# Gated cross-attention with mixture of experts: the unrolled group loops of all five engines written as hardware loops

## The chip, the cores and the metric

The kernel runs on one core of a Trainium2 chip. The metric is device time in microseconds (us): the median of three runs. Its five instruction streams are those of PE (TensorE, matrix multiplies and their weight loads), DVE (VectorE), ACT (ScalarE), POOL (GpSimd) and SP (SyncE, which here only issues DMAs). Each stream is handled in order by the engine's own sequencer; semaphores tie the streams together.

## The reference, cut to what matters

```python
x = x + tanh(g_xattn[0]) * xattn(layernorm(x), ctx_2048, ...)     # x: (4, 256, 256)
x = x + tanh(g_ffn[0])   * moe(layernorm(x), ...)                 # 64 experts, top 6 of 64

# xattn: 8 groups (g), 2 query heads each, head size d = 128
q, k, v = fp8_linear(ln(h), wq | wk | wv)        # q and k are layer-normed per head
qx      = ln(fp8_linear(ln(h), wqx))
kx, vx  = split(cond @ w_kv_x.T)                 # kx is layer-normed
core    = softmax(q  @ k.T  / sqrt(d)) @ v       # per group and head
xout    = softmax(qx @ kx.T / sqrt(d)) @ vx
out     = fp8(concat(core, xout)) @ wproj.T * scale
```

## The kernel before

The attention is worked through in eight groups g of heads, and inside each group over the four batches b of 256 tokens. One function `body(g, kind, parity)` on each of PE, DVE, ACT and POOL emits the work of one group; `kind` is "first", "mid" or "last", and `parity` selects one of the two copies of the group's transposed weights. The work is software-pipelined by hand: while batch b of a group is projected (`project`), the scores, the softmax and the transposes of batch b-1 and the output projection of batch b-2 are done, also across the border of two groups.

In one batch PE does: `project` (L1372, L1379), the transposes of the probabilities `fill_pT` (L1418), the transposes of the normed queries and keys `fill_T` (L1391, named TQ, TK and TX), the `scores` (L1409), the products with v `fill_pv` (L1427), the output projection `fill_op` (L1442), and in fixed batches a transpose of the next group's weights `fill_w` (L1337) or of the projection weights `fill_wp` (L1455). DVE does row maxima (L1035), the copies of the transposed probabilities (L1046), the low parts of split operands (L1031), norms (L1021) and rounding helpers (L1051 to L1057). ACT does exponentials (L745), squares and evacuations; POOL the softmax division (L525), powers (L517) and roundings (L532, L535).

Which instruction stands where is written out by hand. Engines meet through counting semaphores: an engine waits until a semaphore has reached a number that follows from g and b (for instance `s.n * 2 + 2`). As g is a number of Python here, all those numbers are constants of the code, and so are the addresses of the weights that SP loads (`load_w`, `load_wp`) and the columns of `rvec` that DVE copies (L1114).

Groups 1 to 6 are emitted by a Python `for` in steps of two groups, so the code of each is in the program once per group. Group 0 (kind "first") and group 7 ("last") stand ahead of and behind it. On SP groups 1 to 5 are emitted the same way, one at a time. Then follow a routing stage and 32 pairs of experts, of which 24 are already in a hardware loop `Fori` of six turns of four pairs on every engine (L1672 on PE, L1295 on DVE, L893 on ACT); the first four and the last four pairs are written out with the same instructions.

Of the kernel before, what the change touches and what calls it, by code (L numbers as in the profile page):

```python
# [5 lines left out]
def flamingo_kernel(nc: bass.Bass, t: dict, out: bass.AP):  # L6
# [12 lines left out]
    G = t["L0_xattn_wk"].shape[0] // D  # L19
# [5 lines left out]
    NTYPE = 2  # L25
    EPS = 1e-5
    E, _, I2 = t["L0_ffn_gate_up_proj"].shape
    I = I2 // 2
    SI = t["L0_ffn_shared_gate_w"].shape[0]
# [14 lines left out]
    with ctx:  # L44
# [248 lines left out]
        class Step:  # L293
# [12 lines left out]
            def fill(self, name):  # L306
                return fill(self.g, self.kind, name, self.at + LAG[name])
# [89 lines left out]
        def _(sp):  # L397
# [14 lines left out]
            def load_w(g):  # L412
                for name, n, at, off in w_srcs:
                    sp.dma_start(w_raw[:, at:at + n, :],
                                 t[name][bass.ds(g * (n * D) + off, n * D), :].rearrange("(r p) h -> p r h", p=P)
                                 ).then_inc(w_loaded, 16)

            def load_wp(g):
                for ty in range(NTYPE):
                    sp.dma_start(wp_raw[:, :, ty, :],  # L420
                                 t["L0_xattn_wproj"][:, bass.ds(g * (HPG * D) + ty * G * HPG * D, HPG * D)]
                                 .rearrange("(o p) d -> p o d", p=P)).then_inc(wp_loaded, 16)
# [29 lines left out]

            sp.wait_ge(aux_filled, fill(0, "first", "W3", 3).filled)
            load_w(2)
            for g in range(1, G - 2):
                sp.wait_ge(aux_filled, fill(g, "mid", "WP1", 2).filled)
                load_wp(g + 1)
                sp.wait_ge(aux_filled, fill(g, "mid", "W3", 3).filled)
                load_w(g + 2)
# [20 lines left out]
        def _(pool):  # L480
# [64 lines left out]
            def body(g, kind, parity):  # L545

                for b, at in steps(g, kind, parity):
                    if kind == "last" and b == NB + 1:
                        f_pow(2)
                    if s := at(2):  # L550
                        round_cat(s, 0)
                    if s := at(0):
                        rstd_of(s, 0)
                        if s.first:
                            quant_sub(1)
                    if s := at(1):
                        p_norm(s, 0)
                        p_norm(s, 1)
                    if s := at(2):
                        round_cat(s, 1)  # L560
                    if s := at(0):
                        rstd_of(s, 1)
                        if s.first:
                            quant_sub(2)
                            quant_sub(3)
                    if s := at(1):
                        p_norm(s, 2)
                        p_norm(s, 3)
                    if kind == "last" and b == NB:
                        f_pow(0)  # L570
                        f_pow(1)

                        nc.gpsimd.memset(xs[:, :, H + E:], -1.0).then_inc(fillers_ready, 1)

            body(0, "first", 0)
            for g in range(1, G - 1, 2):
                body(g, "mid", 1)
                body(g + 1, "mid", 0)
            body(G - 1, "last", 1)
# [53 lines left out]
        def _(act):  # L633
# [197 lines left out]
                        evac_fT(2)  # L831

            body(0, "first", 0)
            for g in range(1, G - 1, 2):
                body(g, "mid", 1)
                body(g + 1, "mid", 0)
            body(G - 1, "last", 1)
# [61 lines left out]
        def _(dve):  # L899
# [282 lines left out]
                        x1_norm(0)  # L1182

            body(0, "first", 0)
            for g in range(1, G - 1, 2):
                body(g, "mid", 1)
                body(g + 1, "mid", 0)
            body(G - 1, "last", 1)
# [118 lines left out]
        def _(pe):  # L1307
# [236 lines left out]
                        router_logits(2)  # L1544

            body(0, "first", 0)
            for g in range(1, G - 1, 2):
                body(g, "mid", 1)
                body(g + 1, "mid", 0)
            body(G - 1, "last", 1)  # L1550
# [148 lines left out]
```

## Time and profile before

| | |
|---|---|
| median of three runs | 825.61 us (823.88 to 825.75) |
| the profiled execution | 825.61 us |
| its span, first to last instruction | 823.8 us |
| time outside the span | 1.8 us |
| mean granted TensorE clock | 0.961 of full speed |
| PE, DVE, ACT, POOL busy | 92%, 75%, 58%, 56% of the span |
| group 0 starts on PE | 28.0 us |
| groups 1 to 6 on PE | 112.0 to 541.3 us, 71.5 or 71.6 us each |
| pairs of experts on PE | 685.3 to 818 us |

The profile has a page (busy times, forty slices of the span, DMA queues, the chain of work that ended last, the costliest groups of instructions) and answers on single lines or stretches: a timeline, busy times by stretch, instructions by line. `DVE`, `ACT` and so on are the engine's data path; a name with q (`DVEq`, `PEldq`, `SPq`) is its sequencer, where waits, register operations, branches and DMA issues run. PEld is the weight load that precedes each matrix multiply. PEclk is the granted clock of TensorE, 1.00 being 2.4 GHz and 0.50 being 1.2 GHz. Times count from the span's first instruction.

### The profile page before, as it was taken

The page shows a single profiled execution, that of the slowest core. Times are in us where ns is not written, and L with a number is a line of the kernel's source. Part 1 is how long each engine was busy: PE and PEld are TensorE (multiplying, and loading weights), DVE is VectorE, ACT ScalarE, POOL GpSimd, SP SyncE. Part 2 cuts the span into 40 slices and gives each one's busy share as a digit, 9 for nine tenths or more (in the row PEclk, how much of TensorE's full clock was granted, in tenths as well). Part 3 has the DMA queues.
Part 4 walks back from the last instruction along what each step waited for, and adds up shares of the span by engine and source line. Part 5 has one row for each costly group of instructions (what it writes and reads, how often), then busy time and mean ns, then how long its engine had stood idle before and what let it go on. Part 6 is the DMA issues. An engine that isn't in the chain of part 4 may idle for free.

```text
span 823.8 us, 16353 instructions
## 1 busy us (share of the span) xinstructions
PE 760.4 (92%) x5307; PEld 630.2 (76%) x5307; DVE 621.7 (75%) x1330; ACT 475.7 (58%) x1266; POOL 459.4 (56%) x592
## 2 busy tenths in 40 slices
PE   3649999999999999999999999999987786999996
PEld 3548888888888888888888888887874554777775
DVE  7897888788888878888888888887887692444454
ACT  3646766777767677776767777666763231222221
POOL 3455766667676666667676666766665313222220
PEclk9758999999999999999999999999998796999999
DMA  6500010010001001000100100000000013666661
GB/s 198 154 26 1 27 52 2 27 53 2 1 27 52 1 28 52 2 1 28 52 1 27 53 2 11 16 2 0 2 1 0 21 46 106 190 186 189 190 198 52
DMA packets 44738, 42.81 MB, mean 52 GB/s; under 512 B 3973, under 2 KB 43642, under 8 KB 44666
## 3 DMA queue, kind: packets, MB, share of 16 engines
q1 hardware_dynamic: 43130, 36.62, 14.9%
q0 software_dynamic: 1536, 5.28, 2.3%
q8 instruction: 39, 0.64, 0.3%
q14 instruction: 33, 0.27, 0.1%
HBM read 39.52 MB, written 2.37 MB: 51 GB/s over the span
## 4 chain that ended last, share of the span: by engine, by line
PE 84%; DVE 8%; ACT 2%; SPq 2%; issue 1%; POOL 1%; DMA 1%; DVEq 0%; POOLq 0%; ACTq 0%
PE proj_ps L1372 14%; PE aux_ps L1427 13%; PE s_ps L1409 11%; PE out_ps L1633 8%; PE aux_ps L1442 8%; PE pT_ps L1418 6%; PE aux_ps L1391 6%; PE proj_ps L1379 5%; PE work_ps L1625 3%; PE aux_ps L1337 3%; PE work_ps L1647 2%; PE work_ps L1615 1%; DVE firsts L1241 1%; DVE rank L1243 1%; PE aux_ps L1455 1%
## 5 line engine op out<-in xcount | busy, mean ns | idle before, releaser
L745 ACT ACTIVATE p_sb<-s_ps,negmax 128x256 f32<-128x256 f32 x256 | 118.6, 473 | 54.2 <-DVE negmax L1035 53.4
L525 POOL TENSOR_SCALAR p_sb<-p_sb,rsum 128x256 f32<-128x256 f32 x256 | 121.1, 489 | 51.0 <-DVE rsum L1040 49.3
L1372 PE MATMUL proj_ps<-wT,xq 128*128 128x128 f32 (+1 forms) x1024 | 136.6, 287 | 4.8 <-issue 4.6
L1372 PEld LDWEIGHTS proj_ps<-wT,xq 128*128 128x128 f32 x1024 | 125.7, 195 | 7.6 <-issue 5.4
L1046 DVE COPY pT_sb<-pT_ps 128x512 f32<-128x512 f32 x128 | 87.6, 685 | 55.2 <-PE pT_ps L1418 54.4
L1427 PE MATMUL aux_ps<-pT_sb,v_sb 128*128 128x512 f32 x256 | 122.4, 600 | 2.7 <-DVE pT_sb L1046 2.7
L1409 PE MATMUL s_ps<-kT,qT 128*128 128x256 f32 x768 | 117.3, 296 | 7.1 <-DVE kT L1031 6.8
L532 POOL TENSOR_TENSOR y_bf<-y_bf,mg_bf 128x512 bf16<-128x512 bf16 x64 | 86.2, 1347 | 65.1 <-DVE mg_bf L1057 65.1
L1409 PEld LDWEIGHTS s_ps<-kT,qT 128*128 128x128 f32 x768 | 99.2, 193 | 10.8 <-DVE kT L1031 7.2
L702 ACT ACTIVATE sq<-proj_ps 128x768 f32<-128x768 f32 x64 | 52.0, 812 | 82.0 <-PE proj_ps L1379 82.0
L517 POOL TENSOR_TENSOR rstd<-var,minus_half 128x6 f32<-128x6 f32 x64 | 85.8, 1340 | 5.5 <-POOL var L513 0.4
L535 POOL TENSOR_TENSOR catq<-y_bf,mg_bf 128x512 fp32r<-128x512 bf16 x64 | 84.8, 1325 | 5.0
L1035 DVE TENSOR_REDUCE negmax<-s_ps 128x2 f32<-128x512 f32 x128 | 85.2, 680 | 2.0 <-PE s_ps L1409 1.8
L758 ACT ACTIVATE y_bf<-aux_ps,smooth_g 128x256 bf16<-128x256 f32 x128 | 54.0, 478 | 37.8 <-issue 37.3
L1633 PE MATMUL out_ps<-eo,onehot 128*128 128x256 f32 x512 | 73.3, 295 | 0.6 <-ACT eo L869 0.6
L1442 PE MATMUL aux_ps<-wpT,catq 128*128 128x256 f32 x512 | 68.9, 289 | 4.7 <-POOL catq L535 4.7
L1633 PEld LDWEIGHTS out_ps<-eo,onehot 128*128 128x128 f32 x512 | 65.4, 191 | 9.9 <-issue 8.6
L1418 PE MATMUL pT_ps<-ident,p_sb 128*128 128x128 f32 x512 | 71.8, 273 | 0.5 <-POOL p_sb L525 0.5
L1391 PEld LDWEIGHTS aux_ps<-ident,qk_tok 128*128 128x128 f32 x384 | 42.5, 142 | 37.9 <-DVE qk_tok L1021 32.0
L1427 PEld LDWEIGHTS aux_ps<-pT_sb,v_sb 128*128 128x128 f32 x256 | 44.7, 193 | 34.9 <-issue 34.9
L623 POOL DMA_INDIRECT gx<-rows_dram,idx_cur x32 | 32.5, 1017 | 66.0 <-DVE w_slot L1257 56.1
L1442 PEld LDWEIGHTS aux_ps<-wpT,catq 128*128 128x128 f32 x512 | 65.0, 195 | 5.5 <-issue 5.0
(163 smaller groups left out, 1386.5 us busy)
## 6 DMA issues: line engine op xcount, KB each, us to landing
w_up<-in_L_ffn_gate_up_proj SPq DMA_DIRECT2D x32, 384.0 KB, 3.5
w_down<-in_L_ffn_down_proj SPq DMA_DIRECT2D x32, 192.0 KB, 3.4
wp_raw<-in_L_xattn_wproj SPq DMA_DIRECT2D x16, 256.0 KB, 2.9
w_raw<-in_L_xattn_wq SPq DMA_DIRECT2D x8, 256.0 KB, 2.6
w_raw<-in_L_xattn_wqx SPq DMA_DIRECT2D x8, 256.0 KB, 3.6
w_raw<-in_L_xattn_w_kv_x SPq DMA_DIRECT2D x16, 128.0 KB, 3.5
rows_dram<-xs SPq DMA_DIRECT2D x1, 1288.0 KB
x_sb<-in_x SPq DMA_DIRECT2D x4, 256.0 KB, 3.4
```

What stands on the lines that cost most here:

```text
L517: nc.gpsimd.tensor_tensor(rstd[:, tt, :], var6[:, tt, :], minus_half[:, 0:6], ALU.pow).then_inc(rstd_ready, 1)
L525: ins = nc.gpsimd.tensor_scalar(p_sb[:, r, st, :], p_sb[:, r, st, :], rsum[:, r, st:st + 1], 1.0, ALU.mult, ALU.mult)
L532: nc.gpsimd.tensor_tensor(yc_bf[:, ty, :], yc_bf[:, ty, :], mg_bf[:, ty, :], ALU.add).then_inc(catq_ready, 1)
L745: ins = nc.scalar.activation(p_sb[:, r, st, :], s_ps[:, r % 2, st, :], ACT.Exp, bias=negmax[:, r, st:st + 1], accum_out=psum_row[:, r, st: ...
L1046: nc.vector.tensor_copy(pT_sb[:, r // 2, r % 2, :, :], pT_ps[:, r % 2, :, :]).then_inc(pT_ready, 1)
L1372: nc.tensor.matmul(dst, xq[:, s.b, ty, c, tt * P:(tt + 1) * P], wT[:, s.gpar, part, c, bank * 512 + at:bank * 512 + at + width], start=(c ...
L1391: ins = nc.tensor.transpose(aux_ps[:, f.bank, a * SEQ + tt * P:a * SEQ + (tt + 1) * P], qk_tok[:, tt, blk * D:(blk + 1) * D], ident[:, :])
L1409: ins = nc.tensor.matmul(s_ps[:, k % 2, st, :], qT[:, a, ty, h, st * P:(st + 1) * P], kT[:, b, ty, :], start=(i == 0), stop=(i == 2))
L1418: ins = nc.tensor.transpose(pT_ps[:, r % 2, tt, st * P:(st + 1) * P], p_sb[:, r, st, tt * P:(tt + 1) * P], ident[:, :])
L1427: ins = nc.tensor.matmul(aux_ps[:, f.bank, :], v_sb[:, s.b, tt, ty, :], pT_sb[:, ty, :, tt, :], start=(tt == 0), stop=(tt == TPB - 1))
L1442: ins = nc.tensor.matmul(aux_ps[:, f.bank, tt * H:(tt + 1) * H], catq[:, s.par, blk, tt * P:(tt + 1) * P], wpT[:, part, blk, :], start=(bl ...
L1633: ins = nc.tensor.matmul(out_ps[:, n, :], onehot[:, u % 2, n * P:(n + 1) * P], eo[:, part, :], start=False, stop=False, skip_group_check=True)
```

## The change

The five Python loops over the middle groups become hardware loops. PE, DVE, ACT and POOL take three turns of two groups; SP takes five turns of one group. The loop variable g is then a register, so every number that depends on it (semaphore targets, DMA addresses, the column of `rvec`) is computed by register instructions in the loop body, and each turn but the last ends in a branch back. Nothing else changes: groups 0 and 7, all tiles and the order of the engines' work stay.

```diff
             load_w(2)
-            for g in range(1, G - 2):
+            with sp.Fori(1, G - 2) as g:
                 sp.wait_ge(aux_filled, fill(g, "mid", "WP1", 2).filled)
                 load_wp(g + 1)
...
             body(0, "first", 0)
-            for g in range(1, G - 1, 2):
+            with pool.Fori(1, G - 1, 2) as g:
                 body(g, "mid", 1)
                 body(g + 1, "mid", 0)
             body(G - 1, "last", 1)
...
-            for g in range(1, G - 1, 2):
+            with act.Fori(1, G - 1, 2) as g:
...
-            for g in range(1, G - 1, 2):
+            with dve.Fori(1, G - 1, 2) as g:
...
-            for g in range(1, G - 1, 2):
+            with pe.Fori(1, G - 1, 2) as g:
```

The two places below show what this does to the streams. ISA and REGISTER_ALU are register instructions (one ISA row may do several additions or products), and x4 is a run of four alike.

On PE, at the end of batch 3 of the loop's second group, where the turn ends. Before, the instructions of the next group follow at once:

```order
L1442 MATMUL aux_ps<-wpT,catq 128x256 x16
L1427 MATMUL aux_ps<-pT_sb,v_sb 128x512 x2
L1391 MATMUL aux_ps<-ident,qk_tok 128x128 x4
L1418 MATMUL pT_ps<-ident,p_sb 128x128 x4
L1391 MATMUL aux_ps<-ident,qk_tok 128x128 x4
L1372 MATMUL proj_ps<-wT,xq 128x256 x4
```

Now:

```order
L1442 MATMUL aux_ps<-wpT,catq 128x256 x16
L1427 MATMUL aux_ps<-pT_sb,v_sb 128x512 x2
L1386 REGISTER_ALU
L365 REGISTER_ALU
L1391 MATMUL aux_ps<-ident,qk_tok 128x128 x4
L1414 REGISTER_ALU
L1418 MATMUL pT_ps<-ident,p_sb 128x128 x4
L1391 MATMUL aux_ps<-ident,qk_tok 128x128 x4
L1547 REGISTER_ALU
L1547 COMPARE_AND_BRANCH
L1372 MATMUL proj_ps<-wT,xq 128x256 x4
```

The matrix multiplies are the same; register instructions stand between them, and the branch stands ahead of the next projection. (The last row is that of group 7, which is reached when the branch is not taken; a taken branch goes to the loop's head, whose projection has two ISA rows ahead of it.)

On DVE, at the start of a turn: `smooth_g` is the copy of L1114, `ss` the sum of squares, `negmax` the row maxima of the scores, `qk_tok` the normed queries and keys. Before, behind the copy of the probabilities that ends a group:

```order
L1046 COPY pT_sb<-pT_ps 128x512
L1114 COPY smooth_g<-rvec 128x2 x2
L1012 TENSOR_REDUCE ss<-sq 128x6
L1035 TENSOR_REDUCE negmax<-s_ps 128x2 x2
L1031 TENSOR_TENSOR qT<-qk_f,qT 128x512
L1040 RECIPROCAL rsum<-psum_row 128x2
L1021 TENSOR_TENSOR qk_tok<-proj_ps,rstd 128x768
```

Now, at the loop's head (the first row is the entry from group 0):

```order
L1185 UNCONDITIONAL_BRANCH
L1185 ISA
L1114 COPY smooth_g<-rvec 128x2
L1114 ISA
L1114 COPY smooth_g<-rvec 128x2
L1011 ISA
L1012 TENSOR_REDUCE ss<-sq 128x6
L1034 ISA
L1035 TENSOR_REDUCE negmax<-s_ps 128x2
L1034 REGISTER_ALU
L1035 TENSOR_REDUCE negmax<-s_ps 128x2
L1031 TENSOR_TENSOR qT<-qk_f,qT 128x512
```

The same seven operations stand in the same order, with a register instruction ahead of most of them. Over one turn the loop body holds 26 ISA and 77 REGISTER_ALU on PE among 976 matrix multiplies of the code, 26 and 133 on DVE among 236 operations, 20 and 115 on ACT among 208, 22 and 57 on POOL among 128.

## Rows read from the trace of the kernel before

**Rows 1.** The page: busy time, share of the span, instructions of PE.

```profile
PE 760.4 (92%) x5307; PEld 630.2 (76%) x5307; DVE 621.7 (75%) x1330; ACT 475.7 (58%) x1266; POOL 459.4 (56%) x592
```

**Rows 2.** By stretch: length, busy (x) of PE, PEld, DVE, ACT, POOL; PEclk; DMA share; GB/s.

```profile
112.00:541.30 429.30, 429.30 (x3099) 368.47 (x3098) 355.35 (x709) 306.92 (x817) 293.00 (x384) 1.00 0.07 21
255.10:326.60 71.50, 71.50 (x518) 61.38 (x517) 59.30 (x119) 51.12 (x137) 48.83 (x64) 1.00 0.08 23
```

**Rows 3.** The page's DMA queues that load code: packets, MB, share of 16 engines.

```profile
q8 instruction: 39, 0.64, 0.3%
q14 instruction: 33, 0.27, 0.1%
```

**Rows 4.** The same queues in the stretch 200 to 343 us (two groups).

```profile
q8 instruction: 9, 0.15, 0.5%
q14 instruction: 7, 0.06, 0.1%
```

**Rows 5.** All DMA queues in the stretch 722 to 796 us (expert pairs in the loop).

```profile
q1 hardware_dynamic: 13942, 11.18, 50.5%
q0 software_dynamic: 885, 3.08, 14.8%
```

**Rows 6.** PE's branch of the existing loop: ns min/median/max, first and last start.

```profile
L1672 PEldq COMPARE_BRANCH  x6: 76/210/247, 719.4 to 798.8; - x6
```

**Rows 7.** Timeline of PE: start, length; L1615 opens a pair of experts.

```profile
779.91 0.44 PE L1615 MATMUL work_ps<-ident,gx 128*128 128x128 f32 x2
783.88 0.44 PE L1615 MATMUL work_ps<-ident,gx 128*128 128x128 f32 x2
...
803.71 0.44 PE L1615 MATMUL work_ps<-ident,gx 128*128 128x128 f32 x2
807.68 0.44 PE L1615 MATMUL work_ps<-ident,gx 128*128 128x128 f32 x2
```

**Rows 8.** Sequencer instructions recorded under line 365: ns min/median/max.

```profile
L365 PEldq EVENT_SEMAPHORE  x590: 51/51/4908, 22.9 to 813.4; - x197
...
L365 PEldq ALU_OP  x18: 32/32/42, 707.4 to 794.8; - x18
...
L365 DVEq ALU_OP  x6: 40/40/40, 707.1 to 786.4; - x6
```

**Rows 9.** Timeline at the border of groups 2 and 3, several engines.

```profile
254.75 0.63 PE L1391 MATMUL aux_ps<-ident,qk_tok 128*128 128x128 f32 x4
255.13 2.09 PE L1372 MATMUL proj_ps<-wT,xq 128*128 128x256 f32 x16
...
258.45 0.68 DVE L1046 COPY pT_sb<-pT_ps 128x512 f32<-128x512 f32 x1
259.05 0.59 DVE L1114 COPY smooth_g<-rvec 128x2 f32<-128x2 f32 x2
...
261.12 0.47 ACT L745 ACTIVATE p_sb<-s_ps,negmax 128x256 f32<-128x256 f32 x1 [0.70 <-DVE negmax L1035]
...
262.35 0.96 DVE L1021 TENSOR_TENSOR qk_tok<-proj_ps,rstd 128x768 f32<-128x768 f32 x1
...
262.53 0.96 PE L1409 MATMUL s_ps<-kT,qT 128*128 128x256 f32 x6
...
263.36 0.39 PE L1372 MATMUL proj_ps<-wT,xq 128*128 128x256 f32 x1
```

**Rows 10.** Timeline of SP and PE there: last weight load issued, its first use.

```profile
251.61 0.93 SPq L414 DMA_DIRECT2D w_raw<-in_L_xattn_w_kv_x  x2
...
261.84 0.83 PE L1337 MATMUL aux_ps<-center,w_raw 128*128 128x128 f32 x6
```

**Rows 11.** Timeline of PE after group 7's idle, then the stretch behind it.

```profile
615.08 2.21 PE L1409 MATMUL s_ps<-kT,qT 128*128 128x256 f32 x12 [2.31 <-DVE kT L1031]
...
616.00:619.40 3.40, 3.40 (x10) 2.09 (x9) 3.30 (x10) 0.77 (x3) 0.05 (x1) 0.50 0.00 0
```

**Rows 12.** The page's DMA issues: count, KB each, median us to landing.

```profile
p_sb<-in_ctx SPq DMA_DIRECT2D x1, 1024.0 KB, 5.8
...
out<-x_sb SPq DMA_DIRECT2D x4, 256.0 KB, 2.1
```

## The prediction, as it was put on record

> **What bounds the kernel now.** I read the busy times of the page first: PE is busy 92% of the span [rows 1]. Then the busy times by stretch, since a share over the span mixes stages. Over groups 1 to 6, the part that the change touches, PE is busy 429.30 of 429.30 us at full clock, and one group takes 71.5 us in which DVE is busy 59.3, ACT 51.1 and POOL 48.8 us [rows 2]. So PE sets the pace there, and any time in which PE stands still, or in which another engine makes it stand still, is added in full. DVE is the next: it has 12.2 us free in a group, 3.0 in each of the four batches. The change removes no operation of an engine. It can only act through the sequencers: the branches, the register instructions, and the way in which code reaches them. So the views that matter are the queues that load code, the records of the loop that the kernel already has, and the timeline at the border of two groups.
>
> **The branches and the code.** Queue q8 brought 39 packets with 0.64 MB, 16.4 KB each, and q14 33 packets of 8.2 KB [rows 3]. q8 is PE's: PE has 5307 matrix multiplies and as many weight loads [rows 1], less the 5 x 248 that the expert loop repeats, and with the 590 waits of line 365 [rows 8] that makes some 9,960 in the program; 0.64 MB over them is 64 bytes for each. So PE's code is loaded about once, piece by piece, while it runs. In 143 us, two groups, q8 brought 9 packets, 0.15 MB, and q14 7 packets for the other engines together [rows 4]. That is what one turn of the new loop needs too, and a little more for the register instructions. In the existing loop, between 722 and 796 us, neither queue moved anything [rows 5], though four branches back were taken there: its body, 248 matrix instructions and 25 others on PE, is 17 KB, about one packet. So a body of one packet is kept. Whether a body of nine packets is kept, no row shows.
>
> If it is not kept, each taken branch finds its target gone and the engine waits for a packet. Such a wait is not in this trace. From below it costs nothing (the code is kept, or is fetched ahead of the branch); it is not a gain. From above it costs the longest landing of a load, 5.8 us for 1 MB [rows 12]. I take the shortest landing, 2.1 us [rows 12], since a packet is small, plus the time that a packet holds its DMA engine: 0.3% of 16 x 823.8 us over 39 packets is 1.0 us on q8, and 0.1% over 33 is 0.4 us on q14 [rows 3]. That makes 3.1 us for PE and 2.5 us for the others. There are two taken branches on each of the four compute engines (three turns), at PE's borders near 255 and 398 us.
>
> What lies beside what: PE reaches its branch when the four transposes of TK have been handed over, and the projection follows them 0.4 us later [rows 9]. This head start of 0.4 us about covers the branch itself, 0.21 us [rows 6], and the two register instructions at the loop's head, so PE stands still for about 3.1 us. ACT ends its turn at about the same point and its 2.5 us run beside PE's 3.1; nothing is added. POOL ends its turn in a stretch with idle time (PE's output projection asks for its result some 9 us later), nothing is added. DVE is the exception. Its last operation of a turn is the copy of probabilities that PE transposes only after the new turn's first projection (258.45 us), so its wait comes after PE's. DVE goes on to its next operation at 259.05, 0.6 us after the start of the copy [rows 9]; with 2.5 us from the copy's start it goes on 1.9 us late, with the branch 2.0. From there the chain is tight: the row maxima release the exponentials, for which ACT sat idle 0.70 us, and these release PE's next scores at 262.53 [rows 9]. So DVE's 2.0 us reach PE. A border costs 3.1 + 2.0 = 5.1 us, two cost 10.2 us. The third time the branch is not taken and the code runs straight on.
>
> The Trainium skill has a rule on this (Runtime: NRT & Kernel Launch, section Instruction fetch mechanics): code is prefetched in order only, and a taken branch whose target is outside the window that is held makes the engine fetch the target page first; it gives 128 KiB as the window of PE and 32 KiB for most engines. By that page PE's body of about 2290 instructions does not fit in 2048, while DVE's 436 would fit in 512, so that only PE's wait would stay and the sum below would be 4.0 us less. The trace agrees with the rule as far as the one-packet loop goes [rows 5]. The number above does not use it.
>
> **Clock.** After an idle stretch of 2.31 us PE ran at 0.50 for 3.4 us [rows 11], which takes up to 1.7 us. The same could follow a 3.1 us stop. From below it is nothing: PE is busy throughout on both sides. I take nothing and keep 2 x 1.7 = 3.4 us for the range.
>
> **The register instructions.** A turn adds 103 on PE, 159 on DVE, 135 on ACT and 79 on POOL, less the pure waits that they take with them. They run on the sequencer, beside the data path, 32 ns each on PE and 40 ns on DVE [rows 8]. From below they cost nothing: in the existing loop a pair takes 3.97 us, and so does a pair of the last four, which are written out with constants [rows 7]. Even with the branch in between no time is lost. From above: they are exposed where PE waits directly for DVE and DVE has short operations. That is so at PE's second projection: DVE's norm starts at 262.35 and takes 0.96 us, and PE's projection starts at 263.36, 0.05 us after it [rows 9]. Between the border and this norm DVE works without a gap through seven operations, ahead of most of which there is now a register instruction. At 0.04 to 0.1 us for each of five to seven that would be 0.2 to 0.5 us in a batch, and 24 batches (three turns of eight) give 5 to 12 us. As most DVE operations last over 0.6 us and hide what stands behind them, I take 0.15 us, 3.6 us in all, and keep 0 and 12 for the range.
>
> **SP.** Its loads get register addresses. The last load for the next group is issued by 252.54 and first used at 261.84 [rows 10]; even at 5.8 us to land [rows 12] there are 3.5 us of cover, against some tenths for the register instructions. Nothing is added. SP's body is 17 instructions, less than the loop that is kept.
>
> **Sum.** The profiled execution took 825.61 us (span 823.8 and 1.8 outside), which is also the median. 825.6 + 10.2 + 3.6 = 839.4 us, 1.7% slower.
>
> **The rivals.**
> *A, only PE waits for code.* DVE's and ACT's code together is under seven packets in two groups [rows 4], so their bodies may be kept while PE's nine packets are not. Then 2 x 3.1 + 3.6 = 9.8: 835.4 us.
> *B, the code is kept, or fetched ahead.* The loop that stands shows it for one packet [rows 5]. Then what stays is the register part, 0 to 3.6 us, and the branches, at most 2 x 0.2: 826 to 829.6, middle 828.
> *C, the waits for constants become slow.* If the register instructions cost the upper bound of 12 us on DVE's chain, with the code waits and the clock: 825.6 + 10.2 + 12 + 3.4 = 851 us. Against it stands the pair of 3.97 us [rows 7].
> *D, faster.* Today's nine packets in two groups [rows 4] could each hold PE up for a moment; if the loop's code were kept, this would go. Its place is every packet of turns two and three, 18 in all, its price at most the pitch of a short hold. As PE has no idle time in 429.30 us [rows 2] it must hide in the records' overlap; at 0.2 us each it is 3.6 us: 822 us. It wins only if the code is kept and the register instructions cost under 1 us.
>
> **How the numbers follow.** Forecast (both PE and DVE wait for code) 0.45: 839.4, by itself 832 to 848. A 0.25: 835. B 0.16: 828. C 0.09: 851. D 0.05: 822. The range 828 to 849 leaves out D, most of C and the lower half of B, about 0.2. A measurement of this kernel can tell about 0.3%, 2.5 us, from no change: slower means over 828.1, faster under 823.1. The forecast, A and C are slower, and a third of B: 0.84. The rest of B is the same, 0.11, and D is faster, 0.05.
>
> **What would show it.** In the changed profile: PE's stretch of groups 1 to 6 longer than 429.3 us by 13.8; in the page PE's idle time up by about that; in the timeline two stops of PE of 3 us, at the first projection behind each taken branch (near 255 and 402 us), and a second stop near 4 us later at the third scores, released by DVE's maxima; between them a period of 71.5 plus 0.6 us for a group. q8 would still bring 39 packets or more: a count near 21 would mean that the code is kept, and B or D. If the time is added evenly and the borders show nothing, it is C. I would be wrong in the main step if the branches at the borders are followed by PE's projection within 0.5 us.

## The result, and the profile after

| | before | after |
|---|---|---|
| median, us | 825.68 (823.88 to 828.07) | 848.59 (847.05 to 850.7) |
| the profiled execution | 825.61 | 847.05 |
| its span | 823.8 | 845.5 |

The ratio is 1.0276 with a 95% interval of 1.0245 to 1.0309: the loops cost 2.8%, some 23 us (21.4 between the two profiled executions). Forecast were 839.4 us and a range of 828 to 849. The sign holds, the time was missed by 9 us, and the median lies inside the range by 0.4 us only.

From the page of the changed kernel, the lines that answer to [rows 1] and [rows 3]:

```profile
PE 767.8 (91%) x5307; PEld 635.1 (75%) x5307; DVE 624.1 (74%) x1330; ACT 475.0 (56%) x1266; POOL 458.4 (54%) x592
...
q8 instruction: 44, 0.72, 0.4%
q14 instruction: 43, 0.35, 0.1%
```

The operations are the same in number. PE was busy 7.4 us longer than in [rows 1] while the span grew by 21.7, so the loss is not idle time alone: the same work also took longer. The code queues brought 44 and 43 packets, where [rows 3] has 39 and 33: with the code of four groups gone from the program, more of it was loaded.

By stretch, one row for each group from 1 to 6 behind one for all six; the columns are those of [rows 2]:

```profile
111.50:563.00 451.50, 439.55 (x3097) 376.38 (x3096) 357.58 (x709) 306.48 (x816) 291.79 (x384) 0.98 0.07 20
111.50:183.30 71.80, 71.59 (x517) 61.39 (x517) 59.48 (x119) 50.99 (x136) 48.77 (x64) 1.00 0.08 23
183.30:259.20 75.90, 72.22 (x519) 61.49 (x517) 61.72 (x123) 52.28 (x140) 50.76 (x66) 1.00 0.08 23
259.20:339.10 79.90, 78.03 (x516) 67.53 (x517) 57.67 (x114) 49.95 (x135) 46.33 (x63) 0.92 0.07 21
339.10:415.00 75.90, 72.24 (x518) 61.47 (x516) 61.57 (x123) 52.21 (x139) 50.82 (x66) 1.00 0.08 23
415.00:490.70 75.70, 73.46 (x516) 63.02 (x517) 57.63 (x114) 50.02 (x135) 46.27 (x63) 0.98 0.07 22
490.70:563.00 72.30, 72.00 (x518) 61.48 (x516) 59.51 (x119) 51.02 (x137) 48.84 (x64) 1.00 0.03 9
```

The six groups take 451.5 us instead of 429.3, 22.2 more, which is the whole loss (the rest of the program took half a microsecond less). In [rows 2] PE had no idle time here and a group took 71.55; now it is busy for 439.55 us, 10.25 more, and idle for 11.95. Three patterns stand in these rows. Groups 2 and 4 end at a taken branch and hold 3.68 and 3.66 us of idle time of PE. Groups 3 and 5 begin behind one: they hold 1.87 and 2.24 us of idle time, and PE's own work is longer, 78.03 and 73.46 us, at a granted clock of 0.92 and 0.98. Groups 1 and 6, which meet no taken branch, are 0.25 and 0.75 us too long.

The branches themselves, in the answers on the loop lines of PE, DVE and ACT (ns min/median/max, first and last start):

```profile
L1547 PEldq COMPARE_BRANCH  x3: 83/3338/3473, 255.4 to 562.7; - x3
...
L1185 DVEq COMPARE_BRANCH  x3: 55/63/63, 265.2 to 566.4; - x3
...
L834 ACTq COMPARE_BRANCH  x3: 40/45/45, 255.9 to 563.2; - x3
```

On PE the wait for code is inside the branch's record: 3.34 and 3.47 us where it is taken, 83 ns where it is not. The branch of the one-packet loop in [rows 6] took 210 ns. On DVE and ACT the record is short and the wait comes behind it, as idle time that the profile gives to "issue". The timeline at the first border (compare [rows 9]; idle time before an operation and its releaser in brackets):

```profile
255.26 0.63 PE L1391 MATMUL aux_ps<-ident,qk_tok 128*128 128x128 f32 x4
...
258.69 1.02 ACT L728 ACTIVATE qk_f<-aux_ps,vec 128x256 f32<-128x256 f32 x2 [2.24 <-issue]
...
259.19 3.75 PE L1372 MATMUL proj_ps<-wT,xq 128*128 128x256 f32 x16 [3.30 <-issue]
...
265.12 0.69 DVE L1046 COPY pT_sb<-pT_ps 128x512 f32<-128x512 f32 x1 [3.94 <-PE pT_ps L1418]
...
268.17 0.30 DVE L1114 COPY smooth_g<-rvec 128x2 f32 x2 [2.37 <-issue]
...
269.31 1.28 DVE L1035 TENSOR_REDUCE negmax<-s_ps 128x2 f32<-128x512 f32 x2
...
270.11 0.47 ACT L745 ACTIVATE p_sb<-s_ps,negmax 128x256 f32<-128x256 f32 x1 [2.63 <-DVE negmax L1035]
...
271.43 0.97 PE L1409 MATMUL s_ps<-kT,qT 128*128 128x256 f32 x6 [1.62 <-DVE qT L1031]
...
272.45 1.95 PE L1372 MATMUL proj_ps<-wT,xq 128*128 128x256 f32 x8
```

PE hands over the transposes of TK and stands still for 3.30 us. ACT waits 2.24 us at the same time and is done first. DVE goes on to L1114 3.05 us behind the start of its copy, where [rows 9] has 0.60. Maxima, exponentials and the low part of the queries are late with it, and PE stands still again, 1.62 us, ahead of the third scores. Then look at the lengths: the same projection of sixteen multiplies that took 2.09 us in [rows 9] takes 3.75, and eight of them at 272.45 take 1.95. PE is at half clock there. Three stretches of this kernel, same columns as above, the clock ahead of the DMA share and GB/s:

```profile
258.90:265.70 6.80, 6.51 (x31) 6.54 (x31) 1.28 (x2) 2.25 (x4) 0.94 (x1) 0.50 0.02 4
...
272.50:279.30 6.80, 6.80 (x32) 6.80 (x33) 3.48 (x9) 2.92 (x10) 3.27 (x4) 0.50 0.01 2
...
415.90:419.30 3.40, 3.40 (x18) 3.40 (x18) 0.69 (x1) 0.43 (x1) 0.00 (x0) 0.50 0.00 0
```

That is 17 us at 1.2 GHz, one stretch behind each of the two stops at the first border and one behind the first stop at the second. In the kernel before PEclk was 1.00 over all six groups [rows 2].

So the 22.2 us divide as follows. The stops at PE's branches, with the idle time around them, are 3.68 + 3.66 = 7.3 (3.30 and 3.43 in the timeline). The second stops, which DVE causes, are 1.87 + 2.24 = 4.1 on the same count (1.62 and 1.92 in the timeline; groups without a border hold 0.21 and 0.30 us of idle time too). Groups 3 and 5 are 8.35 and 4.15 us too long; less their idle time, and less 0.25 each for what group 1 shows of register work, 6.2 + 1.7 = 7.9 is the clock. What stays is 2.9 for the register instructions: 0.25 in each of groups 1, 3 and 5, and 0.67, 0.69 and 0.75 in groups 2, 4 and 6 (lengths less stops less 71.55).

### The profile page after: what moved, and what is told of

Same layout as the page of the kernel before. It is cut to its first block, busy times and chain, and to the rows that moved or that the text cites. A ratio compares the mean times of both kernels' runs of the same rounds, so it can differ in the third digit from the quotient of the medians.

```text
span 845.5 us, 17655 instructions
## 1 busy us (share of the span) xinstructions
PE 767.8 (91%) x5307; PEld 635.1 (75%) x5307; DVE 624.1 (74%) x1330; ACT 475.0 (56%) x1266; POOL 458.4 (54%) x592
## 4 chain that ended last, share of the span: by engine, by line
PE 77%; DVE 9%; issue 5%; POOL 3%; ACT 3%; SPq 1%; DMA 1%; DVEq 0%; POOLq 0%; ACTq 0%
PE proj_ps L1372 13%; PE aux_ps L1427 11%; PE s_ps L1409 10%; PE out_ps L1633 8%; PE aux_ps L1442 8%; PE pT_ps L1418 6%; PE aux_ps L1391 5%; PE proj_ps L1379 5%; PE work_ps L1625 3%; PE work_ps L1647 2%; PE aux_ps L1337 2%; PE work_ps L1615 1%; DVE firsts L1241 1%; POOL rstd L517 1%; DVE rank L1243 1%
## 5 line engine op out<-in xcount | busy, mean ns | idle before, releaser
L1372 PE MATMUL proj_ps<-wT,xq 128*128 128x128 f32 (+1 forms) x1024 | 140.0, 292 | 11.8 <-issue 11.7
L1372 PEld LDWEIGHTS proj_ps<-wT,xq 128*128 128x128 f32 x1024 | 129.2, 200 | 15.2 <-issue 12.8
L1427 PE MATMUL aux_ps<-pT_sb,v_sb 128*128 128x512 f32 x256 | 122.5, 601 | 2.7 <-DVE pT_sb L1046 2.7
L1427 PEld LDWEIGHTS aux_ps<-pT_sb,v_sb 128*128 128x128 f32 x256 | 44.7, 193 | 34.9 <-issue 34.9
```

The source lines that it names most:

```text
L1372: nc.tensor.matmul(dst, xq[:, s.b, ty, c, tt * P:(tt + 1) * P], wT[:, s.gpar, part, c, bank * 512 + at:bank * 512 + at + width], start=(c ...
L1427: ins = nc.tensor.matmul(aux_ps[:, f.bank, :], v_sb[:, s.b, tt, ty, :], pT_sb[:, ty, :, tt, :], start=(tt == 0), stop=(tt == TPB - 1))
```

## The experiments

My theory: each engine whose loop body is not held loads it anew at a taken branch; PE's and DVE's waits reach the end of the kernel one after the other, and PE's clock falls behind such stops. The rivals: only PE waits for code; the register instructions or the branch itself are what costs; PE's clock is a consequence of something else. The times compared were measured beside each other.

**One engine's loop alone, or all but one.** The change is kept on the named engines and undone on the others. On PE alone:

```diff
             body(0, "first", 0)
-            for g in range(1, G - 1, 2):
+            with pe.Fori(1, G - 1, 2) as g:
                 body(g, "mid", 1)
                 body(g + 1, "mid", 0)
```

> The kernel before with only PE's loop as a hardware loop; DVE, ACT, POOL and SP stay unrolled. Theory (each engine waits for its own code at a taken branch, PE's and DVE's waits add up, and each long stop costs clock behind it): PE's two branches last 3.3 to 3.5 us as in the changed kernel, PE's register instructions cost under 1 us, the half clock behind each stop 1.7 to 3.4 us: 825.7 + 7.0 + 5 + 0.7 = 838.4 us, and no second stop ahead of the third scores. Rival (the time goes mainly through the chain of the other engines, PE's stop would be covered): under 830 us.

Measured 838.95 us (835.22 to 840.46) against 826.72 (823.67 to 827.39) of before: ratio 1.0142, 1.0104 to 1.0180, as the theory had it. The branches took 3.6 and 3.9 us. Groups 1 to 3 by stretch:

```profile
112.40:183.70 71.30, 71.09 (x516) 61.25 (x516) 58.68 (x119) 50.78 (x136) 48.71 (x64) 1.00 0.08 24
183.70:259.10 75.40, 71.66 (x519) 61.44 (x517) 62.21 (x124) 53.39 (x141) 51.04 (x66) 0.99 0.08 23
259.10:333.30 74.20, 73.96 (x516) 64.12 (x517) 56.38 (x113) 48.82 (x132) 46.37 (x63) 0.96 0.08 23
```

The stop is there (3.74 us idle), and the second stop is not: group 3 has 0.24 us of idle time. It is 2.6 us too long by its clock of 0.96. Groups 1 and 6, with PE's register instructions in them and no taken branch, take 71.3 and 71.6 us, no longer than before, so PE's cost nothing. The second stop in the changed kernel is therefore not PE's doing.

The opposite, the change on all engines but PE:

> DVE, ACT, POOL and SP as hardware loops, PE unrolled. Theory: PE has no stop of its own; ACT and DVE each wait for code, 2.3 and 2.8 us, and as no stop of PE covers ACT's, PE meets both, at its first scores (behind ACT's kT) and at its third scores (behind DVE's maxima), though partly the second in the shadow of the first: 3 to 4.5 us at each of two borders, 2 us of register instructions on DVE's chain, no or one half-clock stretch: 825.7 + 7.5 + 2 = 835 us, 831 to 839. Rival (the waits of the others are hidden in their idle time): 828 us.

Measured 838.48 us (834.27 to 838.55), ratio 1.0129 (1.0093 to 1.0165), at the upper edge of what was expected: as much as PE's loop alone. A group without a border and one with, then the timeline at the first border:

```profile
183.80:256.10 72.30, 71.94 (x520) 61.38 (x517) 59.56 (x119) 51.06 (x137) 48.86 (x64) 1.00 0.08 24
256.10:331.80 75.70, 72.24 (x519) 61.41 (x517) 58.94 (x119) 50.93 (x137) 48.68 (x64) 1.00 0.07 23
```

```profile
258.94 1.02 ACT L728 ACTIVATE qk_f<-aux_ps,vec 128x256 f32<-128x256 f32 x2 [2.04 <-issue]
...
260.74 0.69 DVE L1031 TENSOR_TENSOR kT<-qk_f,kT 128x512 fp32r<-128x512 f32 x1 [2.77 <-ACT kT L739]
...
261.48 1.70 PE L1409 MATMUL s_ps<-kT,qT 128*128 128x256 f32 x12 [1.69 <-DVE kT L1031]
...
264.07 0.30 DVE L1114 COPY smooth_g<-rvec 128x2 f32 x2 [2.04 <-issue]
...
267.19 0.95 PE L1409 MATMUL s_ps<-kT,qT 128*128 128x256 f32 x6 [1.51 <-DVE qT L1031]
```

PE's stop is gone, and with it the cover over ACT's wait. ACT's 2.04 us now reach PE through the keys (1.69 us), and DVE's reach it as before (1.51 us). There is no half clock here, although PE stopped twice. A group costs 0.4 to 0.8 us over 71.55 without a border, which is the register part with PE's instructions absent. So it lies with the other engines.

On DVE alone:

> Only DVE's loop as a hardware loop. Theory: at each border DVE goes on 2.8 us after its last copy began instead of 0.6, PE's third scores come 1.6 to 2.2 us late as in the changed kernel, and the register instructions on DVE's chain carry most of the 1.0 us per turn that the first turn of the changed kernel shows: 825.7 + 4.0 + 2.5 = 832 us. Rival (DVE's wait is only late because PE's stop went before it): 828 us.

Measured 836.99 us (835.61 to 837.53), ratio 1.0123 (1.0097 to 1.0150). This decides against the rival above (828 us), by which DVE's wait is late only behind PE's stop, and against rival A of the prediction, by which DVE's code is kept. Timeline at the first border, and the stretch behind it:

```profile
261.89 0.30 DVE L1114 COPY smooth_g<-rvec 128x2 f32 x2 [2.25 <-issue]
...
265.01 0.95 PE L1409 MATMUL s_ps<-kT,qT 128*128 128x256 f32 x6 [1.73 <-DVE qT L1031]
```

```profile
266.10:272.90 6.80, 6.80 (x32) 6.80 (x33) 3.41 (x10) 2.91 (x10) 3.29 (x5) 0.50 0.00 0
```

DVE waits 2.25 us, PE 1.73, and 6.8 us at half clock follow. That clock is what the expected 832 had left out: group 3 was 5.4 us too long, group 5, with a stop of 1.68 us and full clock, 2.3. Groups 1, 2, 4 and 6 took 71.7, 72.1, 72.1 and 72.1 us, nearly the register part of the whole change: most of it is DVE's.

On ACT, POOL and SP:

> Only ACT's, POOL's and SP's loops as hardware loops. Theory: ACT waits about 2.3 us for code at each border; in the changed kernel that ran beside PE's stop, here it does not, and PE's first scores wait for kT, which ACT delivers 2 us late: 825.7 + 4 + 1 = 830.7 us. Rival (ACT's wait is hidden in its own idle time, as the prediction had it for the changed kernel): 826.5 us.

Measured 831.89 us (831.05 to 834.32), ratio 1.0070 (1.0047 to 1.0094). And on POOL and SP alone, to see whose these 5 us are:

> Only POOL and SP have the loop; PE, DVE and ACT are written out. The prediction put their share at nothing, since POOL ends its turn beside idle time and SP's loads have 3.5 us of cover. Theory: 825 to 828 us, within 0.3% of before, and the 5 us of the kernel with ACT, POOL and SP looped are ACT's. Rival (POOL's wait for code reaches PE by the rounded results of the output projection): 2 to 4 us over before, 828 to 831.

Measured 826.58 us (823.84 to 828.11) against 825.91, ratio 1.0001 (0.9985 to 1.0016). POOL's and SP's loops cost nothing. q14 in the page of this kernel:

```profile
q14 instruction: 30, 0.25, 0.1%
```

That is three packets fewer than [rows 3], with POOL's turns in the program once instead of three times: POOL's body was kept. POOL takes its branch at 254.3 us, and between 252 and 268 us q14 brings no packet. With ACT's loop added it is 37 packets in all, two of them between 252 and 268 us; with DVE's loop alone it is 39, two of them between 257 and 268 us, about DVE's branch at 258.9. So these two bodies were loaded anew. POOL's next operation starts at 256.8 us, when DVE releases it, so even a wait of some 2 us for code would have been hidden. The 5.2 us are ACT's, by difference: ACT's loop was not run alone. ACT's wait reaches PE in the timeline of the kernel with ACT, POOL and SP:

```profile
257.76 1.02 ACT L728 ACTIVATE qk_f<-aux_ps,vec 128x256 f32<-128x256 f32 x2 [2.19 <-issue]
...
259.56 0.69 DVE L1031 TENSOR_TENSOR kT<-qk_f,kT 128x512 fp32r<-128x512 f32 x1 [3.00 <-ACT kT L739]
...
260.30 1.89 PE L1409 MATMUL s_ps<-kT,qT 128*128 128x256 f32 x12 [1.84 <-DVE kT L1031]
```

Half clock follows here too, while PE does the products with v (L1427):

```profile
261.70:265.10 3.40, 3.40 (x7) 1.64 (x6) 3.11 (x7) 1.93 (x8) 2.56 (x5) 0.51 0.00 0
```

The prediction called ACT's wait hidden beside PE's. In the changed kernel it is. It was cover, not slack: alone it costs. PE's loop alone costs 12.2 us and DVE's 10.3; their sum of 22.5 is nearly the 22.9 of the whole change, in which ACT's stop lies beneath PE's.

**Is it the stops that halve the clock?** No kernel tests this by itself; the profiled executions, one of each kernel, show the following. In groups 1 to 6 of the kernels that do the whole computation, half clock stands nowhere but at a stop of PE of over 1.5 us. All ten stops of 3.3 to 4.1 us had 3.4 or 6.8 us of it behind them: two in the changed kernel, two with PE's loop alone, and six in the shorter loops of 2030 and 1774 instructions that follow below. With PE's loop alone PEclk is 0.50 from 258.3 to 265.1 us, and PE, after 3.58 us of standing still, starts again only at 259.13, so the slow multiplies are not what makes the stop. Of ten shorter stops in those kernels, 1.5 to 1.9 us, three had it behind them. What decides for the shorter ones stays open.

**How much code PE keeps.** Three kernels with the loop on PE alone and ever less work in it, so a smaller body. They leave out parts of the computation, and their times show nothing but the branches. The first, which leaves out the low part of the projection:

```diff
+                parts = 1 if s.kind == "mid" else 2
...
-                        for part in range(2):
+                        for part in range(parts):
                             nc.tensor.matmul(dst, xq[:, s.b, ty, c, tt * P:(tt + 1) * P],
```

> As the run with only PE in a hardware loop, but the body is shorter: in the middle groups the projection leaves out its low part (8 of 16 multiplies of L1372), so the output is another. By its count the body has about 2030 instructions of 64 bytes, 7.9 code packets of 16.4 KB, against 2286 (8.9 packets) before. Theory (PE keeps a fixed amount of code, somewhere under 8.9 packets; a body that fits is not loaded again): if it keeps 8 and more, the two taken branches last 0.2 us and q8 brings 14 to 16 packets less; if it keeps 7 or less, they last 3.3 us. Rival (any body of several packets is loaded again): 3.3 us. Open between the two; this run brackets the size.

> As before, and in the middle groups also the third term of the scores and the two correction terms of L1379 are left out: about 1774 instructions, 6.9 packets. Theory: the branches last 0.2 us, q8 brings some 13 packets fewer than with every turn loaded. Rival (any body of several packets is loaded again): 3.3 us each.

> As before, and in the middle groups one of the scores' three terms alone and the output projection's high part alone are kept: about 1518 instructions, 5.9 packets. Theory: 0.2 us. Rival: 3.3 us each; if even this body is loaded again, the size kept is far below the body, or nothing behind a branch is kept beyond a packet or two.

The three took 825.22, 826.35 and 807.72 us, one run each, and owe much of that to the work left out. What counts are the branches. The answers for the second and the third kernel:

```profile
L1549 PEldq COMPARE_BRANCH  x3: 83/4026/4099, 250.9 to 539.4; - x3
```

```profile
L1550 PEldq COMPARE_BRANCH  x3: 76/213/247, 248.3 to 520.6; - x3
```

With 2030 and 1774 instructions in the body (7.9 and 6.9 packets) a taken branch takes 3.4 to 4.1 us and q8 brings 41 and 38 packets. With 1518 (5.9 packets) it takes 0.21 to 0.25 us and q8 brings 19. The same programs of 1774 and 1518 with the groups written out, below, bring 33 and 30. So 1774 as a loop loads more code than written out, and 1518 eleven packets less. The 0.2 us that I expected of 1774 was wrong. The code is kept or it is not, and the border lies between 5.9 and 6.9 packets; where a body starts within a packet was not varied.

**The loop's price with the code kept and not kept.** The last two bodies again, each beside its twin with the groups written out:

```diff
-            with pe.Fori(1, G - 1, 2) as g:
+            for g in range(1, G - 1, 2):
```

> This kernel leaves out in groups 1 to 6 the low part of the projection weights, the second and third term of the scores and the correction terms of L1379 and the low part of the output projection; all loops over the groups are written out. It is the twin of the loop with a body of 1518 matrix instructions, of which one look gave 807.7 us with branches of 0.21 and 0.25 us. Theory (the cost of PE's loop is the wait for code and what follows from it): the written-out twin takes the same time as its loop within 2 us, 806 to 809. Rival (the loop costs something beside the code, such as register instructions or a drain at the branch): 797 to 804, several us under its loop.

> The same computation with the loop on PE alone, timed in the same rounds. Theory: 0 to 2 us over its written-out twin, q8 19 packets, no stop of PE over 0.5 us at the branches. Rival: 4 us or more over it.

> As before, but with two of the three score terms and the whole output projection kept in groups 1 to 6: the written-out twin of the loop with a body of 1774 matrix instructions, of which one look gave 826.35 us with branches of 4.03 and 4.10 us. Theory (wait for code, what follows from it, and the clock): 10 to 14 us under its loop, 812 to 816. If PE's free time in this lighter kernel covers the stops: 4 us or less under it, 822 to 826.

> The same computation as the written-out twin of 1774 with the loop on PE alone. Theory: 824 to 828 us, 10 to 14 over its twin, q8 38 packets, two stops of about 4 us at the branches. If the twin is within 4 us of it, the stops are covered by PE's free time here.

| body of PE | written out | loop | difference |
|---|---|---|---|
| 1518 | 802.05 (801.57 to 803.52) | 804.95 (801.85 to 808.17) | 2.9 |
| 1774 | 816.08 (814.73 to 816.41) | 824.75 (821.18 to 825.68) | 8.7 |

Groups 1 to 6 together, then one group with the border behind it and the next, for the twin and the loop of 1774:

```profile
111.30:531.00 419.70, 357.06 (x2330) 280.08 (x2329) 351.81 (x709) 303.80 (x817) 292.00 (x384) 1.00 0.07 21
```

```profile
182.00:256.30 74.30, 59.60 (x391) 46.70 (x389) 61.78 (x124) 52.91 (x141) 51.57 (x66) 1.00 0.07 23
256.30:325.30 69.00, 60.12 (x388) 48.13 (x388) 55.73 (x113) 48.41 (x132) 45.78 (x63) 0.98 0.08 24
...
112.20:538.50 426.30, 358.38 (x2330) 283.08 (x2328) 352.57 (x709) 304.07 (x817) 292.04 (x384) 0.99 0.07 21
```

and for the twin and the loop of 1518:

```profile
111.50:517.90 406.40, 319.99 (x1948) 237.55 (x1946) 353.44 (x709) 304.03 (x817) 292.03 (x384) 1.00 0.07 22
```

```profile
112.20:519.70 407.50, 322.09 (x1945) 238.17 (x1945) 353.84 (x709) 305.29 (x816) 292.09 (x384) 1.00 0.07 21
```

A loop whose code is held adds 1.1 us to the six groups. One that is 256 instructions longer adds 6.6. Both loops have the branch and PE's register instructions, so neither carries the cost: the loading of the code does. The difference of 8.7 is under the 10 to 14 that I expected. In this lighter kernel PE is busy only 59.5 us of a group's 70, and the group after the border makes up 1.0 us of the 4.3. The smaller pair came out between theory and rival: its written-out twin took 802.05 us, where the rival had it (797 to 804), and the difference of 2.9 is above the 2 of the theory and below the rival's 4, with ranges that overlap. In the profiled executions it is 1.8 us: 1.1 in the six groups, and 0.7 ahead of group 1, where the loop is not yet running and the granted clock was 0.86 against 0.89.

## Why the prediction missed by nine microseconds

Point by point, against the profiled execution (847.05 us; 21.4 over before).

- **What bounds the kernel.** Held. PE sets the pace, and every stop of PE or of the chain that feeds it was added in full.
- **PE's body is loaded anew.** Held, and of the right size: 3.1 us forecast, branches of 3.34 and 3.47 measured; with the idle time around them 7.3 us for both borders in place of 6.2. It was put together from 2.1 for the landing, a row of a data transfer, and 1.0 for the packet, from q8's share. The total is confirmed, its two parts are not: the other kernels show 3.4 to 4.1 us.
- **DVE's wait reaches PE, one after the other with PE's.** Held: 2.0 us a border forecast, 1.87 and 2.24 of idle time measured (single stops of 1.62 and 1.92), and 0.24 when DVE is written out. The place is the one named, the third scores. "4 us later" was wrong: the scores start 12.2 us behind the first projection, and in [rows 9] already 7.4 us.
- **ACT's and POOL's waits add nothing.** Held for the sum. For POOL the reason given was not needed: it has no wait, since its body is kept. For ACT the cover is PE's own stop, and costs 5.2 us where that is gone.
- **Clock: "I take nothing and keep 2 x 1.7 = 3.4 us for the range."** This is the term that failed. It measured 7.9 us. Two errors are in it. The only row on the question, [rows 11], showed a half-clock stretch behind a stop of 2.31 us, and I forecast one of 3.1 us at each border, in groups without other idle time; nothing in the profile spoke for zero against the one row at hand. And the bound counted one stretch of 3.4 us for each border, when I had forecast two stops for each and had no row that says a stretch ends after 3.4. The runs show stretches of 6.8 us, and a stretch behind a second stop. With 7.9 in that place the sum is 847.3. That the measured time still fell inside the range is in part luck. With the 3.4 us kept for the clock the sum ends at 842.8; the rest of the way to 849 was room for other terms, such as the registers with up to 12 us, which did not come.
- **Register instructions.** 3.6 us forecast, 2.9 measured. The engine was right as well: DVE alone shows 0.15 and 0.55 us in the two groups of a turn, PE none. That they act by delaying PE's second projection was not isolated.
- **SP.** Held, nothing.
- **The rivals.** A (only PE waits) is refuted by DVE alone, 10.3 us over before. B (the code is kept) is true of POOL alone here; on PE it holds for a body of 1518. C had a time near the measured one, for another reason: its large term, 12 us for registers, is not there. D did not occur.

The Trainium skill (Runtime: NRT & Kernel Launch, section Instruction fetch mechanics) gives the mechanism, and the trace agrees with that: a taken branch to code that is not held makes the engine load it before it goes on, 3.3 to 4.1 us on PE. With the sizes that the same section states, 128 KiB for PE and 32 KiB for most engines, the measurement differs and decides. DVE's body of 436 instructions, 27.9 KB if each has 64 bytes as on PE, was loaded anew; so was PE's of 1774, 113.5 KB, while 1518, 97 KB, was kept. As the page was followed only for rival A, the sum did not suffer by it.

## What to carry to other kernels

Before a long stretch is put into a hardware loop, count the body of each engine against the code that it holds: if it fits, the loop is nearly free (1.1 us over six groups here), if not, every taken branch is a stop of some 2 to 4 us, on each engine at its own place in the order, so the stops add up where one engine does not cover the other. Price such a stop with the clock behind it: where PE was busy without a gap, stops of over 3 us always had 3.4 to 6.8 us at half clock behind them, which costs up to half of that, and stops of 1.5 to 1.9 us had between nothing and 6.8. And loops can be taken engine by engine: POOL and SP could be looped here at no cost, the others are better written out at these body sizes.

## What the runs showed of the hardware

- The length of the half clock behind a stop varies, and behind a short stop it is not certain. A stop of 3.3 us was followed by 6.8 us at 0.50, one of 3.4 us by 3.4; two of 4.1 us in the loop of 1774, where PE had idle time anyway, by 3.4 each; a stop of 1.73 us by 6.8, one of 1.84 by 3.4, one of 1.62 by 6.8; seven others of 1.5 to 1.9 us by none. In the lighter kernels PE idles over 1 us some thirty-six times in six groups, and half clock of 3.4 us stands once in the written-out twin of 1518, with no loop at all. I have no rule for it, only the rows. It is also a likely reason for the spread of the changed kernel's runs, which was not tested: those of 845.61 and 847.05 us had a mean clock of 0.958, those of 850.68 and 850.70 one of 0.948 and 0.954.
- On PE a loop body of 5.9 packets of 16.4 KB was kept across a branch back, and one of 6.9 was not. Of the engines whose packets are 8 KB, POOL kept a body of 264 instructions and DVE did not keep one of 436.
- A branch that waits for code is one long record on PE; on DVE and ACT the record stays at 40 to 63 ns and the 2.0 to 2.4 us stand behind it as idle time with no releaser. Whoever reads only the branch's records misses them.
- No version that does the whole computation beats the kernel before; with POOL and SP looped it is level.
